# Two attentions and a mixture of experts: array tiles for the second attention, gating on GpSimd, a new order of the stages

### What does this kernel compute?

```python
# first: attention with decay
k, v = short_conv(k, kconv_w), short_conv(v, vconv_w)
q, k = group_rmsnorm(q, qnw, H), group_rmsnorm(k, knw, H)
cum = cumsum(log_sigmoid(x @ Wf + bf))
scores = q @ k.T * scale + cum[t] - cum[s]         # causal
out = softmax(scores) @ v
out = out / rms(out) * onw * silu(x @ Wg)
out = out @ Wo
# second: attention of 16 heads of width 8, then experts
h = rms(x, n1_w)
ao = softmax(rms(h @ wq.T) @ rms(h @ wk.T).T * 8 ** -0.5) @ (h @ wv.T) @ wo.T
x = x + ao
xf = rms(x, n2_w)
moe = sum(wts[e] * expert[e](xf) for e in range(4))  # two highest gates
```

### What does the change do?

- Scores of the second attention: q is copied plainly (not spread with zeros), each head's product uses 32 rows of the array, and the causal mask of a head is added in one matmul of 384 columns.
- Values of the second attention: four heads at a time, into four column strips. The exponentials have four buffers instead of two.
- The order of the second attention changes on TensorE and ScalarE: two pairs of scores come before the first values, and the transposes of q and k are woven in later.
- The gate of the first attention's output is applied on GpSimd in three parts between the pairs; VectorE scales afterwards (before: GpSimd scaled, VectorE gated).
- The cumulation of the forget gate goes from the end of a period (stage X) to its start (stage A), behind the first projection; its split into three parts, and the low part of the gated expert, go from VectorE to GpSimd.
- The buffers of the gelu outputs, the rings of the banks and VectorE's order follow; they are not all shown.

```diff
-        probs_ring = Ring(2, ATTENTION, segments)
+        probs_ring = Ring(4, ATTENTION, segments)
...
-            def norm_o(seg):
-
-                pool.wait_ge(o_scale.sem, seg.of(o_scale, o_scale.per))
-                for t in range(TT):
-                    pool.tensor_tensor(y[:, t].rearrange("p (h d) -> p h d", d=DH), o_sb[:, t, :, 0:DH],
-                                       r_o[:, t].unsqueeze(2).broadcast_to([P, H, DH]), ALU.mult)\
-                        .then_inc(o_normed.sem, 1)
+            def gate_o(seg, part):
+
+                first, end = O_PARTS[part]
+                hh = slice(2 * first, 2 * end)
+                if part == 0:
+                    wait_used(pool, seg, ["g10", "g11"])
+                    pool.wait_ge(*used(seg, "kT3"))
+                pool.wait_ge(o_copied.sem, seg.of(o_copied, end))
+                num, gate = o_sb[:, :, hh, 0:DH], gs.rearrange("p t (h d) -> p t h d", d=DH)[:, :, hh, :]
+                pool.tensor_tensor(y.rearrange("p t (h d) -> p t h d", d=DH)[:, :, hh, :], num, gate, ALU.mult)\
+                    .then_inc(o_gated.sem, 1)
...
             def exps(seg, block, pairs):
                 for p in pairs:
                     slot, n = score_ring.place(seg, f"{block}{p}")
+                    kept, uses = probs_ring.place(seg, f"{block}{p}")
                     act.wait_ge(scores_ready[slot], n + 1)
-                    act.wait_ge(probs_used[slot], probs_ring.place(seg, f"{block}{p}")[1])
-                    if block == "A":
-                        src = score_banks[slot][:, :, 0:3 * P]
-                        act.activation(probs[slot][:], src, ACT.Exp).then_inc(scores_read[slot], 1)
-                    else:
-                        src = score_banks[slot][:].rearrange("p i t -> p (i t)")[:, 0:6 * P]
-                        act.activation(probs[slot][:].rearrange("p i t -> p (i t)"), src, ACT.Exp)\
-                           .then_inc(scores_read[slot], 1)
+                    act.wait_ge(probs_used[kept], uses)
+                    act.activation(probs[kept][:], score_banks[slot][:, :, 0:3 * P], ACT.Exp).then_inc(scores_read[slot], 1)
...
-            def copy_first_k(seg):
-                kturned, _ = turned_pads(seg, "kpT")
-                act.activation(kTb[:, 0], kturned[:, 0], ACT.Copy).then_inc(k_spread.sem, 1)
-
-            def copy_first_q(seg):
-                qturned, _ = turned_pads(seg, "qpT")
-                for r in range(4):
-                    rows = slice(r * SLOT, (r + 1) * SLOT)
-                    act.activation(qTb[rows, 0, r, :], qturned[rows, 0], ACT.Copy).then_inc(q_spread.sem, 1)
-
-            def copy_other_pads(seg):
-                kturned, kslot = turned_pads(seg, "kpT")
-                act.activation(kTb[:, 1:4].rearrange("p j t -> p (j t)"), kturned[:, 1:4].rearrange("p j t -> p (j t)"),
-                               ACT.Copy).then_inc(work_freed[kslot], 1)
-                qturned, qslot = turned_pads(seg, "qpT")
-                for r in range(2):
-                    rows = slice(r * SLOT, (r + 1) * SLOT)
-                    act.activation(qTb[rows, 1:4, r, :], qturned[rows, 1:4], ACT.Copy).then_inc(q_spread.sem, 1)
+            def copy_k_pads(seg):
+                kturned, slot = turned_pads(seg, "kpT")
+                act.activation(kTb[:].rearrange("p j t -> p (j t)"), kturned.rearrange("p j t -> p (j t)"), ACT.Copy)\
+                   .then_inc(work_freed[slot], 1)
+
+            def copy_q_pads(seg):
+                qturned, slot = turned_pads(seg, "qpT")
+                act.activation(qTb[:, 0], qturned[:, 0], ACT.Copy).then_inc(q_spread.sem, 1)
+                act.activation(qTb[:, 1:4].rearrange("p j t -> p (j t)"), qturned[:, 1:4].rearrange("p j t -> p (j t)"),
+                               ACT.Copy).then_inc(work_freed[slot], 1)
...
-                gelu_of("e2c", h2c), ("B", copy_first_k), ("B", copy_first_q), ("B", fetch_exp),
-                attend_b(0, 1), ("B", copy_other_pads), turn("kT", k_turned, 0), attend_b(2), turn("qT", q_turned, 0),
-                attend_b(3), turn("kT", k_turned, 1), attend_b(4), turn("qT", q_turned, 1), attend_b(5),
-                ("B", lambda s: copy_outT_b(s, 0)),
-                turn("kT", k_turned, 2), attend_b(6), turn("qT", q_turned, 2), turn("kT", k_turned, 3), attend_b(7),
-                turn("qT", q_turned, 3), ("B", lambda s: copy_outT_b(s, 1)),
-                attend_a(0, 1), ("B", copy_aT), attend_a(2, 3), ("B", keep_head), tanh_kg_of("g00"), tanh_kg_of("g01"),
...
+                gelu_of("e3b", h3b), gelu_of("e2c", h2c), ("B", fetch_exp), ("B", copy_k_pads), ("B", copy_q_pads),
+                attend_b(0, 1, 2, 3, 4, 5), turn("kT", k_turned, 0), turn("qT", q_turned, 0), attend_b(6, 7),
+                turn("kT", k_turned, 1), ("B", lambda s: copy_outT_b(s, 0)),
+                turn("qT", q_turned, 1), turn("kT", k_turned, 2), ("B", lambda s: copy_outT_b(s, 1)), turn("qT", q_turned, 2),
+                attend_a(0), turn("kT", k_turned, 3), attend_a(1), turn("qT", q_turned, 3), ("B", copy_aT), attend_a(2, 3),
...
-            def gate_o(seg):
-                wait_used(dve, seg, ["g10", "g11"])
+            def scale_o(seg):
+                dve.wait_ge(o_gated.sem, seg.of(o_gated, 3))
+                dve.wait_ge(o_scale.sem, seg.of(o_scale, o_scale.per))
                 for t in range(TT):
-                    dve.wait_ge(o_normed.sem, seg.of(o_normed, t + 1))
-                    dve.tensor_tensor(y[:, t], y[:, t], gs[:, t], ALU.mult).then_inc(y_ready.sem, 1)
+                    rows_of_y = y[:, t].rearrange("p (h d) -> p h d", d=DH)
+                    dve.tensor_tensor(rows_of_y, rows_of_y, r_o[:, t].unsqueeze(2).broadcast_to([P, H, DH]), ALU.mult)\
+                        .then_inc(y_ready.sem, 1)
 
             def stats_of_o(seg):
...
             def scores_b(seg, p):
                 slot, n = score_ring.place(seg, f"B{p}")
+                if p == 0:
+                    pe.wait_ge(*used(seg, "kpT"))
+                    pe.wait_ge(q_spread.sem, seg.of(q_spread, 1))
+                if p == 2:
+                    pe.wait_ge(*used(seg, "qpT"))
                 pe.wait_ge(scores_read[slot], n)
                 j, r = divmod(2 * p, 4)
-                first, second = (score_banks[slot][:, s] for s in range(2))
-                two = qTb[:, j, r:r + 2, :]
-
-                pe.matmul(first.rearrange("p (i t) -> p i t", i=2), kTb[:, j, 0:P], two, start=True, stop=False)
-                pe.matmul(first.rearrange("p (i t) -> p i t", i=2)[:, :, 0:P], identb[:],
-                          mask[:].unsqueeze(1).broadcast_to([P, 2, P]), start=False, stop=True)
-                pe.matmul(second[:, 0:T].rearrange("p (i t) -> p i t", i=2), kTb[:, j, P:T], two[:, :, P:T],
-                          start=True, stop=False)
-                pe.matmul(second[:, 0:T].rearrange("p (i t) -> p i t", i=2), identb[:],
-                          mask[:].unsqueeze(1).broadcast_to([P, 2, P]), start=False, stop=True)\
-                  .then_inc(scores_ready[slot], 1)
-
-            def values_b(seg, p):
-                slot, n = score_ring.place(seg, f"B{p}")
-                if p == 0:
-
-                    wait_used(pe, seg, ["e0", "q11"] if "E" in seg.offset and "A" in seg.offset
-                              else ["e2b", "e0"] if "E" in seg.offset else ["q10", "q11"])
+                for i in range(2):
+                    pe.matmul(score_banks[slot][:, i, 0:3 * P], identb[:], mask3[:], start=True, stop=False)
+                for cols, keys, toks in ((slice(0, T), slice(0, P), slice(0, T)), (slice(T, T + P), slice(P, T), slice(P, T))):
+                    for i in range(2):
+                        strip = slice((r + i) * SLOT, (r + i + 1) * SLOT)
+                        last = pe.matmul(score_banks[slot][:, i, cols], kTb[strip, j, keys], qTb[strip, j, toks],
+                                         start=False, stop=cols.start == T)
+                last.then_inc(scores_ready[slot], 1)
+
+            def values_b(seg, g):
+
+                if g == 0:
+                    wait_used(pe, seg, [name for block, name in SPARE if block in seg.offset and block != "X"])
                     pe.wait_ge(o_copied.sem, seg.at("B", o_copied, PAIRS))
-                pe.wait_ge(scores_read[slot], n + 1)
-                flat = probs[slot][:].rearrange("p i t -> p (i t)")
-                for s in range(TT):
-                    for i in range(2):
-                        head = 2 * p + i
-                        g, j = divmod(head, 4)
+                kept = []
+                for p in (2 * g, 2 * g + 1):
+                    slot, n = score_ring.place(seg, f"B{p}")
+                    pe.wait_ge(scores_read[slot], n + 1)
+                    kept.append(probs_ring.place(seg, f"B{p}")[0])
+                for s, cols in ((0, slice(0, T)), (1, slice(T, T + P))):
+                    for j in range(4):
```

(142 more changed lines are left out.)

114 lines of the change are left out of this document (29 added, 85 removed), and 4 rows, old and new, of the table WORK.

### What did one profiled run look like?

The page is one execution under the profiler, slowest core; times in us unless marked ns, Lnnn a source line. Parts: engine busy times, 40 slices in busy tenths (PEclk is TensorE's granted clock), DMA queues, the critical chain, the costliest instruction groups (busy, mean ns, idle before and its releaser), DMA issues. The chain is left out here.

```text
span 3118.9 us, 58754 instructions
## 1 busy us (share of the span) xinstructions
PE 2644.0 (85%) x21376; PEld 1780.3 (57%) x21376; DVE 2330.7 (75%) x6178; ACT 1577.5 (51%) x2880; POOL 1087.1 (35%) x1536
## 2 busy tenths in 40 slices
PE   0688898888898888889888889888888988888965
PEld 0455666655566665566665556666556666555653
DVE  5577777778777778777777877777877777787764
ACT  0245445555545555544555554555554455555443
POOL 3233333333243333333333324333333333332430
PEclk9899999999999999999999999999999999999987
DMA  3110111111011111111111101111101111110110
GB/s 116 45 46 23 30 48 43 48 48 44 13 44 46 45 47 46 26 28 48 43 48 48 44 11 45 46 45 48 46 25 30 48 43 48 48 42 14 43 43 4
DMA packets 125111, 128.36 MB, mean 41 GB/s; under 512 B 30485, under 2 KB 111769, under 8 KB 124569
## 3 DMA queue, kind: packets, MB, share of 16 engines
q1 hardware_dynamic: 100248, 74.22, 8.7%
q0 software_dynamic: 24576, 50.38, 6.2%
HBM read 18.85 MB, written 4.98 MB: 8 GB/s over the span
## 5 line engine op out<-in xcount | busy, mean ns | idle before, releaser
L605 POOL TENSOR_TENSOR o_sb<-arena 128x512 f32<-128x512 f32 x128 | 156.1, 1219 | 498.5 <-DVE arena L1078 498.5
L774 ACT ACTIVATE probs<-scores 128x768 f32<-128x768 f32 x256 | 207.1, 809 | 218.7 <-PE scores L1530 218.7
L734 ACT ACTIVATE tanh_a<-work 128x512 f32<-128x512 f32 x256 | 152.7, 597 | 304.6 <-PE work L1454 301.3
L1454 PE MATMUL work<-w_k,xh 128*128 128x512 f16 x1024 | 304.5, 379 | 0.0
L1646 PE MATMUL pv<-probs,vb 128*32 128x256 f32 (+1 forms) x2048 | 256.4, 379 | 52.6 <-ACT probs L777 52.5
L1528 PE MATMUL scores<-arena 128*128 128x256 f16 (+1 forms) x1024 | 240.3, 246 | 0.0
L1529 PE MATMUL scores<-q,k 70*128 70x256 f16 (+3 forms) x1024 | 227.4, 247 | 0.0
L1078 DVE SCALAR_TENSOR_TENSOR arena<-tanh_a,work 128x512 f32<-128x512 f32 x256 | 172.4, 683 | 61.3 <-ACT tanh_a L734 58.9
L777 ACT ACTIVATE probs<-scores 128x768 f32<-128x768 f32 x256 | 204.4, 811 | 22.2 <-PE scores L1627 21.8
L1646 PEld LDWEIGHTS pv<-probs,vb 128*32 128x32 f32 x2048 | 110.4, 121 | 180.3 <-issue 141.5
L1505 PE MATMUL work<-ident,arena 128*128 128x128 f32 x1024 | 179.9, 309 | 32.6 <-DVE arena L1128 19.1
(11 more groups left out here) (332 smaller groups left out, 7455.6 us busy)
## 6 DMA issues: line engine op xcount, KB each, us to landing
arena<-arena SPq DMA_DIRECT2D x512, 64.0 KB, 2.5
arena<-o_sb POOLq DMA_DIRECT2D x512, 64.0 KB, 2.3
k<-arena SPq DMA_DIRECT2D x256, 64.0 KB, 2.5
q<-o_sb POOLq DMA_DIRECT2D x256, 64.0 KB, 2.3
x_load<-in_L_attn_x SPq DMA_DIRECT2D x32, 128.0 KB, 2.1
x_keep<-in_L_attn_x SPq DMA_DIRECT2D x32, 128.0 KB, 2.1
out<-x_keep SPq DMA_DIRECT2D x32, 128.0 KB, 1.8
arena<-in_L_attn_kconv_w SPq DMA_DIRECT2D x1, 2048.0 KB
```

The source lines that it names most:

```text
L774: act.activation(probs[slot][:], src, ACT.Exp).then_inc(scores_read[slot], 1)
L1454: last = pe.matmul(out_ap, lhs(a, j), rhs(b, j), start=start and n == 0, stop=stop and n == total - 1)
```

### How fast was the old version?

| | |
|---|---|
| time, median of 3 runs | 3123.05 us (3121.09 to 3125.72) |
| profiled execution: time, span | 3120.72 us, 3118.9 us |
| mean granted TensorE clock | 0.955 of full speed |
| TensorE matmul (PE) busy | 2644.0 us, 85% |
| VectorE (DVE) busy | 2330.7 us, 75% |
| ScalarE (ACT) busy | 1577.5 us, 51% |
| GpSimd (POOL) busy | 1087.1 us, 35% |

### Faster or slower?

Slower: a run takes 6.2% more time than it did.

The changed kernel takes 3318.74 us (median of 4 runs, 3313.36 to 3319.72) against 3124.14 us, a ratio of 1.0621 with the interval 1.0602 to 1.0639: 195 us slower, where 160 us faster was forecast. The profiled execution has a span of 3316.6 us at a mean granted clock of 0.899 (before: 0.955).

A forecast was written before the change was run, and what follows sets the result against it. TensorE, 85% busy, was taken to set the pace. Gains of 99 + 55 + 68 + 23 = 245 us, less 85 us for new waits, net 160 us, gave 2963 us, range 2875 to 3070 us.

The forecast's parts named there:

- the change acts on the stretch of the second attention: Second attention: TensorE's waits for copies of q (2.11 us) and first exponentials (1.71 us), then slow first values, were the target.
- the 85 us given back for new waits: Second attention: eight transposed units hanging on copies and subtractions, and earlier exponentials, were to cost 85 us.
- Values of four heads at once: Second attention's values: if four heads cost what two did, four of eight pair times go, 3.1 us a block, 99 us.
- the scores, called even: Scores of the second attention: expected to stay about even, with no gain or loss in the sum.
- Cumulation behind the next projection: Forget gate's cumulation, moved behind the next block's first projection: 50 to 60 us removed, 55 in the sum.
- Plain copies and earlier scores: Second attention: half the waits for copies, exponentials and scaled keys (65.3 + 52.5 + 19.1 us) removed, 68 us.
- Slow pairs: Second attention's first values: two slow pairs cost 2 x 0.73 us a block, 47 us; half counted, 23 us.
- 245 us of gain: Whole kernel: sum of the four gains, 99 + 55 + 68 + 23 us, before 85 us given back.
- The rival named: Second attention: four strips gain nothing, transposes and exponentials wait 5 us a block; about 3137 us; slower given 0.11.
- Gating, moved to GpSimd: First attention's output gate: GpSimd, 35% busy, takes small work from VectorE; off the path, no term in the sum.

### Why was the prediction wrong?

The main cause of the 195 us is the order of the stages, not the array tiles or the copies; the gating on GpSimd has a smaller share. With the experts' order, two smaller orders and the place of the last q and k units put back, and all other parts of the change kept, the kernel took 3106.73 us, 212 us less than the change and 0.5% less than the kernel before. The steps gave 76 us (experts' order), 19 us (the two smaller ones) and 117 us (the last units) in that sequence. The other way round, the experts' order put alone into the kernel before cost 146 us.

The step that failed is the sentence that the change acts on the stretch of the second attention, and with it the 85 us given back for new waits: the prediction looked for new waits inside that stretch alone and put the stages behind it at nothing. The waits came there. The change puts the last unit of q behind the second pair of the first attention, and the experts' last matmuls behind the third. The last remainder of q then reaches VectorE late (at 1510.66 in one block of the trace), and behind it, almost without a gap, VectorE works through the routing weights, statistics and copies to the mix of the experts and to the residual sum at 1520.68. The output projection needs the bank that the mix frees, and the gate projections the bank that the residual sum frees. Before, two pairs of the first attention covered the way from the experts' output to the gates; with one pair, and more of VectorE's work ahead of the mix, the wait for the residual sum grew from 15.3 to 82.3 us, that for the mix from 1.9 to 30.1 us. The banks make it a chain: the experts' output takes the bank of q's last unit. With the experts' order alone put back, the wait for the residual sum fell to 14.7 us, and one of 49.8 us for that bank came up ahead of the experts' matmuls; with the last units put back as well it was gone.

The waits cost more than their idle time. In that block, the stage from the output's transposes to the gates and the one behind ran at granted clocks of 0.88 and 0.81 (of 2.4 GHz; 1.2 GHz in parts), against 1.00 before, and the mean over the span fell from 0.955 to 0.899. Of the spans' difference of 197.7 us, idle time is 113.7 us more, time lost to the lower clock while TensorE worked is 187.5 us more, and work at full clock 103.5 us less. With the late experts' order put alone into the kernel before, where the work at full clock stays within 7 us, idle time grew by 67.8 us and the time lost to the lower clock by 77.1 us. No term for the clock was in the sum of new waits. The page "TensorE: Matmul & The Clock Gate" of the Trainium skill, in its Part 1, says that the throttled clock is the default and that activity releases it; the trace agrees, with 1.04 us for two gate matmuls right behind the 2.73 us wait and 0.59 us 5 us later.

The terms of the forecast gain, one by one:

- Values of four heads at once, 99 us: right. Four heads take the time that two took, 0.79 us (0.77 us for two before). But the scores, called even, went from 0.64 to 0.70 us a pair (from their start to the start of the next work), 8 x 0.06 = 0.5 us a block or 15 us back.
- Cumulation behind the next projection, 55 us: the wait of 61.3 us fell to 0.2 us, and the stage of v and y lost 2.38 us a block. The stage that it moved to gained 1.93 us, in it the cumulation's own 0.82 us (1557.13 to 1557.95) and longer waits (for h 39.9 us in place of 12.7). Net 0.45 us a block, 14 us.
- Plain copies and earlier scores, 68 us: the wait for exponentials fell from 52.5 to 0.2 us; that for the copies rose from 65.3 to 92.1 us, since the first scores now wait for the whole of k (1.00 us) and a table load (1.28 us) stands ahead of it; that for scaled keys fell from 19.1 to 6.3 us, but the units now wait longer for banks that VectorE's remainders free, 33.5 us for those of k in place of 0.4 and 0.5 us for those of q in place of 12.6. Net about 17 us (52.3 - 26.8 + 12.8 - 21.0).
- Slow pairs, 23 us: not seen. The stretch of the second attention has a granted clock of 0.78, against 0.83, and loses 3.6 us a block by it, against 3.4. The price of a slow pair was also read too high: 0.73 us takes a pace (0.77 us) from a duration (1.50 us); duration from duration is 0.66 us.

So of the 245 us of gain about 115 were there. With the orders put back the kernel gains 15 us, not 160: its work at full clock is 99 us below the kernel before, but it has 22 us more of idle time and loses 59 us more to the lower clock.

The rival named, 3137 us (four strips gain nothing, and exponentials and transposes wait), had the right sign with the wrong reason, and a far too small size: four strips gained what was hoped, and the wait for exponentials went away. Gating, moved to GpSimd, was counted as off the path. That did not quite hold: with the gating alone moved back, the stages from the transposes of xn to v became 2.38 us a block shorter, but the kernel 43 us slower, because y came late (123.0 us of wait in place of 26.4). With the orders put back and the gating kept on GpSimd, the same two stages are still 0.97 us a block longer than before the change, some 30 us in all, and the wait for the copies of xf is 38.5 us in place of 16.1.

### What carries over to other kernels?

When a change moves a stage, follow what that stage releases: the bank it frees, the list position of what uses it next, and on to the next wait of the limiting engine, not only to the end of the stretch that is rebuilt. A chain that is covered by exactly one piece of other work has no slack to move by that piece; count the cover in us before and after. And price a new wait of TensorE above its idle time, as long as the clock was at its upper level before: here a late order alone cost 68 us of idle time and 77 us of lower clock.

### What did the runs show of the hardware?

VectorE's normalization of xf, 0.28 us alone, took 1.91 us when GpSimd's square of 1.90 us had started just ahead of it. After the change, VectorE and GpSimd:

```profile
1528.49 2.11 DVE L1286 TENSOR_SCALAR xf<-x,xf 128x128 f32<-128x128 f32 x2 [1.08 <-POOL xf L597]
```

```profile
1528.42 1.90 POOL L644 TENSOR_TENSOR arena<-o_sb 128x1024 f32<-128x1024 f32 x1
```

The first of the two operations (1528.49) ends at 1530.40, when the square does (1530.32). It came from the order too: VectorE copied the fourth pair of outputs ahead of the normalization, and that copy lets the square start. With the copy put behind it, no normalization took over 0.29 us; with the late order put alone into the kernel before, without the gating on GpSimd, it again took up to 1.91 us. The page "SBUF — State Buffer" of the Trainium skill (Terms) says that VectorE and GpSimd share a port pair that one holds for a whole instruction while the other blocks; the trace agrees here. VectorE's copies from PSUM kept their median (421 and 422 ns), with GpSimd 126 us busier over the span.

In the scores, the products of two heads on 32 rows each take less than in sequence, but the pair costs more than before, 0.70 us in place of 0.64. One pair before, up to the values:

```profile
1503.26 0.38 PE L1622 MATMUL scores<-qTb,kTb 128*128 128x512 f16 x1
...
1503.69 0.27 PE L1627 MATMUL scores<-mask,identb 128*128 128x256 bf16 x1
1503.90 0.84 PE L1646 MATMUL pv<-probs,vb 128*32 128x256 f32 x8
```

TensorE after the change, the values of four heads (0.79 us to the next start), then masks and products:

```profile
1594.99 0.86 PE L1655 MATMUL pv<-probs,vb 128*32 128x256 f32 x16
1595.78 0.50 PE L1634 MATMUL scores<-mask,identb 128*128 128x384 bf16 x2
1596.21 0.34 PE L1638 MATMUL scores<-qTb,kTb 32*128 32x256 f16 x4
1596.48 0.50 PE L1634 MATMUL scores<-mask,identb 128*128 128x384 bf16 x2
```

The masks, 768 columns, hold the engine for 0.43 us; 512 columns of scores took 0.21 us before (1503.26 to 1503.47), so 0.32 us was to be expected. The four products, 768 columns too, take 0.27 us. The page "TensorEngine Tiling (Array Packing)" (Key Properties) of the Trainium skill says that a change of tiling mode drains the engine; that would fit the extra 0.11 us, and the 0.10 us more that the last mask of 256 columns took before, ahead of the values on 32 columns of the array (0.21 us; 0.11 us ahead of a product of scores), but no run isolates it.
